# Routed feed-forward kernel: tile and expert numbers loaded into registers without the range comparison and assertion

## Chip, core and metric

One Trainium2 chip, one of its NeuronCores. The metric is the device time of one execution in microseconds (us), the median of several; smaller is better. TensorE is written PE, VectorE DVE, ScalarE ACT, GpSimd POOL and SyncE SP, as in the profile.

## What is computed

The input `x` is 32 batches of 128 tokens with 128 features. A self-attention whose two linear layers are modulated by a style vector per batch gives `h`; then each token goes to its two best of eight experts, and the weighted results are added, normalised and added to `x`:

```python
def modulated_linear(x, s, aff_w, aff_b, w, b):
    style = s @ aff_w.T + aff_b
    w_mod = w[None, :, :] * style[:, None, :]
    demod = jax.lax.rsqrt(jnp.sum(w_mod * w_mod, axis=2) + EPS)
    w_mod = w_mod * demod[:, :, None]
    return jnp.einsum('bni,boi->bno', x, w_mod) + b
...
# attention among the 16 heads of each token (q = k = v), then a second modulated_linear gives h
logits = h @ Wr.T + br
topk_vals, topk_idx = jax.lax.top_k(logits, 2)
topk_w = jax.nn.softmax(topk_vals, axis=-1)
for e in range(8):
    cw = jnp.sum(topk_w * (topk_idx == e), axis=-1)
    y = gelu(h @ W1[e].T + b1[e]) @ W2[e].T + b2[e]      # 128 -> 512 -> 128, float32
    out = out + cw[:, None] * y
z = out + h
result = x + layernorm(z) * ln_w + ln_b
```

All 4096 tokens have two experts each, so 8192 rows go through the expert layers.

## The kernel before

**Attention.** The 32 batches are worked on in C = 8 chunks of J = 4. For each chunk PE projects and transposes, DVE multiplies and reduces (`scores`, `attend`), ACT does exponents and scalings, PE gathers the heads and projects again (`gather_heads`, `project_out`, `outputs`), and DVE picks two experts for each token (`choose`) and works out a place for it (`place`).

**Routing.** The places lie in the DRAM table `xs`, divided into tiles of 128 rows; each tile belongs to one expert. POOL writes the tokens of a chunk there with eight indirect DMAs (`scatter`, L317). DVE keeps a table `slot_tab` with a tile number and an expert number for each piece of expert work, called a slot. There are K = 71 slots. Slot n may begin when its list is released: after the scatter of chunk 0 slot 0 is known, after each next chunk eight more, and after the last chunk (number 7) slots 49 to 70, that is 22 slots, at once.

**One slot.** SP (`load_slot`, L230 to L246) waits for the list and for the scatter (L233, L234), loads the tile number from `slot_tab` into a register (L237), starts the DMA of that tile's tokens into `xg` (L238), loads the expert number (L239) and starts the DMA of that expert's first weights into `w1b` or, for the late slots, into space that attention no longer needs (L246). PE transposes the tokens and loads the expert number into a register of its own (`tokens_in`, L809 to L815), does eight matmuls of the first layer (`up`, L825), and later eight of the second with a bias matmul (`down`, L839 and L841), whose weights lie in SBUF and are chosen with the register by `bass.ds(expert * ...)`, five such slices per slot. ACT copies the transposed tokens (L415), applies the gelu (L423) and scales the result (L431); POOL writes it to the DRAM table `yd` with an indirect DMA (`results_out`, L323).

**Order.** Each engine has its own order, written out by hand. On PE and ACT the slots are spread over the attention of later chunks by `places`: at place q come `tokens_in` of the next slot, `up` of this one and `down` of the one before. PE's `ranks` (L798 to L804), which DVE's `place` and so the next scatter need, stands after the fourth place of a chunk. On POOL the scatters of the last chunk stand between the `results_out` of earlier slots. On SP all 71 `load_slot` come one after the other, and behind them `results_in` (L254, L256), which reads the results of each chunk back: for the first seven chunks it waits for slots 0 to 62, for the last one for all 71. Then DVE adds, normalises (`combine`) and SP stores the output.

Of the kernel before, what the change touches and what calls it, by code (L numbers as in the profile page):

```python
# [19 lines left out]
def adaln_ffn(nc, x, xt, heads, small, w1s, w2t, norm, b2, out):  # L20
# [14 lines left out]
    E, Q = w2t.shape[1], w2t.shape[2]  # L35
# [26 lines left out]
    def home(n):  # L62

        r = release[n]
        return n - TOP * J * r + E - 1, r

    def chunk_of(r):

        return min(r, C - 1)
# [8 lines left out]
    TILES = E * CAP + E - 1  # L78
# [4 lines left out]
    with ExitStack() as ctx:  # L83
        def sb(name, shape, dt=f32):
            return ctx.enter_context(nc.sbuf_tensor(name, shape, dt))
# [60 lines left out]
        slot_tab = sb("slot_tab", [128, LISTS, 2], i32)  # L146
# [16 lines left out]
        def up_weights(n):  # L163

            if LATE <= n < LATE + len(late):
                return late[n - LATE], None
            m = n if n < LATE else n - len(late)
            return w1b[:, m % NB], m - NB
# [36 lines left out]
        with nc.Block() as block:  # L205
            @block.sync
            def _(sp):
                def load(dst, src, done):
                    sp.dma_start(dst, src).then_inc(done, 16)  # L209

                load(head_sb[:, :], heads, s["heads_in"])
                load(small_sb[:, :], small, s["small_in"])
                load(norm_sb[:, :], norm, s["norm_in"])
                load(b2_sb[:, :], b2, s["b2_in"])
                load(x_in[:, 1], xt[:, J:2 * J], xT_in[1])

                sp.wait_ge(s["fill_set"], 1)
                rows = fill[:, :, :].rearrange("p r f -> p (r f)")
                whole = xs.rearrange("(p r) f -> p (r f)", p=128)
                for n in range(0, TILES * W, FILL * W):  # L220
                    m = min(FILL * W, TILES * W - n)
                    load(whole[:, n:n + m], rows[:, 0:m], s["filled"])
                load(w2T[:, :, :, :], w2t, s["w2_in"])
                load(xall[:, :, :], x, s["res_in"])
                sp.wait_ge(s["b2_split"], 1)
                load(b2d, b2s[:, :, :], s["b2_kept"])
                sp.wait_ge(s["b2_kept"], 16)
                load(b2p[0:P, :, :], b2d.rearrange("e a f -> a e f"), s["b2_placed"])

                def load_slot(n):  # L230

                    p, r = home(n)
                    sp.wait_ge(s["slots_ready"], r + 1)  # L233
                    sp.wait_ge(scattered[chunk_of(r)], 16 * TOP * J)  # L234
                    if n >= NX:
                        sp.wait_ge(y_out[(n - NX) % NY], 16 * ((n - NX) // NY + 1))
                    tile = sp.value_load(slot_tab[p:p + 1, r, 1:2], min_val=0, max_val=TILES - 1)  # L237
                    load(xg[:, n % NX], xs[bass.ds(tile * 128, 128), :], xg_in[n % NX])  # L238
                    expert = sp.value_load(slot_tab[p:p + 1, r, 0:1], min_val=0, max_val=E - 1)  # L239
                    weights, used = up_weights(n)  # L240
                    if used is None:
                        sp.wait_ge(s["s_ready"], C)
                        sp.wait_ge(s["av_ready"], C * J)
                    elif used >= 0:
                        sp.wait_ge(s["h_ready"], used + 1)
                    load(weights, w1s[bass.ds(expert * F, F), :], w1_in[n % NX])  # L246

                def results_in(c):

                    if c == 0:  # L250
                        sp.wait_ge(s["o_ps"], J * (C + 1))
                    last = K if c == C - 1 else TOP * J * (C - 1) + E - 1
                    for u in range(NY):
                        sp.wait_ge(y_out[u], 16 * len(range(u, last, NY)))  # L254
                    rows = yd[c * 128 * J * TOP:(c + 1) * 128 * J * TOP, :]
                    load(yg[:, c], rows.rearrange("(p j t) f -> p j t f", j=J, t=TOP), y_in[c])  # L256

                def store(c):
                    sp.wait_ge(s["fin_ready"], c + 1)
                    load(out[:, c * J:c * J + J], res[:, c], s["out_done"])  # L260

                for n in range(K):
                    load_slot(n)
                for c in range(C):
                    results_in(c)
                for c in range(C):
                    store(c)
                for u in range(NY):
                    sp.wait_ge(y_out[u], 16 * len(range(u, K, NY)))
                sp.wait_ge(s["out_done"], 16 * C)  # L270
# [469 lines left out]
            def _(pe):  # L740
                PE = nc.tensor

                def transpose(dst, src, n=128):
                    return PE.transpose(dst, src, ident[0:n, 0:n])  # L744
# [62 lines left out]
                expert_of = {}  # L807

                def tokens_in(n):  # L809
                    p, c = home(n)  # L810
                    pe.wait_ge(xg_in[n % NX], 16 * (n // NX + 1))
                    if n:
                        pe.wait_ge(s["xgT_ready"], n)
                    transpose(pxg, xg[:, n % NX, 0:F]).then_inc(s["xg_ps"], 1)
                    expert_of[n] = pe.value_load(slot_tab[p:p + 1, c, 0:1], min_val=0, max_val=E - 1)  # L815

                def up(n):
                    u = n % 2
# [25 lines left out]
                def places(c, a, b):  # L844

                    for q in range(c * PLACES + a, c * PLACES + b):
                        if q + 1 in slot_at:
                            tokens_in(slot_at[q + 1])
                        if q in slot_at:
                            up(slot_at[q])  # L850
                        if q - 1 in slot_at:
                            down(slot_at[q - 1])
# [71 lines left out]
```

## Time and profile before

| | |
|---|---|
| median of 3 runs | 380.67 us (379.96 to 381.6) |
| the profiled execution | 381.71 us, its span 380.0 us |
| busy shares of the span | PE 69%, PE weight loads 62%, DVE 72%, ACT 58%, POOL 45% |
| chain that ended last | DVE 34%, PE 24%, issue 12%, SP's queue 10%, ACT 10%, DMA 5%, POOL 3% |
| mean granted clock of PE | 0.887 |

The span runs from the first to the last instruction of the profiled execution. The chain is the work that ended last, followed back from the end through what released each step; "issue" is time on it in which the engine waited for nothing that the profile shows. SP's own instructions are not counted as busy; they show in the chain as SPq. Instructions of PE's sequencer, such as register loads, show as PEldq or, in a gap before a matmul, as "issue".

### The profile page before, as it was taken

What the parts mean: (1) busy time and instruction counts of PE and PEld (TensorE: products, weight loads), DVE (VectorE), ACT (ScalarE), POOL (GpSimd) and SP (SyncE); (2) the same over time, 40 slices, a digit from 0 to 9 for tenths busy, and PEclk for the clock granted to TensorE, in tenths of its full rate; (3) what the DMA queues carried; (4) which work ended last, traced back from release to release, by engine and by line L of the source; (5) the groups of instructions that cost most, each with busy time, mean ns of one, the idle gap of its engine ahead of it and who ended that gap; (6) DMA issues with size and microseconds to landing.
All of it is one profiled execution on the core that took longest, in us unless ns stands there. A gap on an engine that the chain in (4) does not pass through costs nothing.

```text
span 380.0 us, 7562 instructions
## 1 busy us (share of the span) xinstructions
PE 263.6 (69%) x2022; PEld 235.0 (62%) x2022; DVE 272.3 (72%) x499; ACT 221.4 (58%) x649; POOL 171.3 (45%) x168
## 2 busy tenths in 40 slices
PE   4125724755759988988997997799787999891000
PEld 2005604645648986976995997698677888791000
DVE  3679999999999989988998995942900000019996
ACT  3342351454468599588689756748563676670632
POOL 6000008308408736855874872786773444443000
PEclk9999955866958999999999998999998999996555
DMA  6999994101156176136527515623755666686016
GB/s 239 405 420 415 412 423 191 43 35 37 54 149 170 44 181 167 48 88 165 128 64 169 155 50 121 170 74 93 186 147 141 172 167 167 158 265 257 31 34 187
DMA packets 35219, 62.90 MB, mean 166 GB/s; under 512 B 5389, under 2 KB 18911, under 8 KB 34923
## 3 DMA queue, kind: packets, MB, share of 16 engines
q1 hardware_dynamic: 29851, 52.11, 45.4%
q0 software_dynamic: 4320, 8.47, 6.3%
q10 hardware_dynamic: 1008, 1.84, 1.4%
q8 instruction: 19, 0.31, 0.4%
q14 instruction: 21, 0.17, 0.2%
HBM read 34.33 MB, written 28.52 MB: 165 GB/s over the span
## 4 chain that ended last, share of the span: by engine, by line
DVE 34%; PE 24%; issue 12%; SPq 10%; ACT 10%; DMA 5%; POOL 3%; ACTq 0%; POOLq 0%
DVE av L574 8%; PE pH L825 6%; DVE prod L538 5%; PE pY L839 5%; SPq L209 5%; DVE SF L540 4%; PE pO L771 4%; PE pZ L771 4%; SPq L237 3%; SPq L239 3%; DMA xg<-xs 2%; ACT h L423 2%; DVE kT L676 2%; POOL xs L317 2%; DVE av L673 1%
## 5 line engine op out<-in xcount | busy, mean ns | idle before, releaser
L317 POOL DMA_INDIRECT xs<-zrow,row_x x64 | 78.9, 1233 | 96.6 <-DVE zrow L605 78.0
L323 POOL DMA_INDIRECT yd<-yb,xg x71 | 86.6, 1220 | 77.1 <-ACT yb L431 53.8
L839 PE MATMUL pY<-w2T,h 128*128 x568 | 76.9, 279 | 6.6 <-ACT yb L431 4.4
L423 ACT ACTIVATE h<-pH,w1b 128x128 f32<-128x128 f32 x224 | 64.6, 380 | 23.6 <-PE pH L825 23.6
L839 PEld LDWEIGHTS pY<-w2T,h 128*128 128x128 f32 x568 | 70.6, 195 | 9.1 <-issue 9.1
L574 DVE TENSOR_TENSOR av<-pair 128x2048 f32<-128x2048 f32 x32 | 71.2, 2287 | 0.3
L825 PE MATMUL pH<-xgT,w1b 128*128 128x128 f32 x448 | 65.7, 293 | 7.2 <-issue 3.7
L825 PEld LDWEIGHTS pH<-xgT,w1b 128*128 128x128 f32 x448 | 58.5, 204 | 13.5 <-issue 10.9
L672 DVE TENSOR_TENSOR av<-av 128x512 f32<-128x512 f32 x8 | 5.3, 668 | 64.8 <-DMA av<-yd 64.6
L771 PE MATMUL pO<-ident,av 128*128 128x128 f32 x256 | 35.8, 301 | 8.5 <-DVE av L574 8.5
L538 DVE TENSOR_TENSOR prod<-pX,pair 128x4608 f32<-128x4608 f32 x8 | 39.6, 4952 | 2.8 <-ACT pair L376 2.8
L540 DVE TENSOR_REDUCE SF<-prod 128x576 f32<-128x4608 f32 x8 | 39.6, 4954 | 0.3
L771 PEld LDWEIGHTS pO<-ident,av 128*128 128x128 f32 x256 | 32.9, 157 | 9.8 <-issue 6.5
L771 PE MATMUL pZ<-ident,av 128*128 128x128 f32 x256 | 32.4, 282 | 0.0
L431 ACT ACTIVATE yb<-pY,xg 128x128 f32<-128x128 f32 x71 | 27.7, 390 | 4.9 <-PE pY L841 4.9
L771 PEld LDWEIGHTS pZ<-ident,av 128*128 128x128 f32 x256 | 30.3, 148 | 0.1
L744 PE MATMUL pG<-ident,xg 128*128 128x128 f32 x71 | 20.7, 292 | 10.9 <-DMA xg<-xs 7.3
L395 ACT ACTIVATE oT<-pO,style 128x128 f32<-128x128 f32 x16 | 5.9, 368 | 30.2 <-PE pO L771 30.2
L415 ACT COPY xgT<-pG 128x128 f32<-128x128 f32 x71 | 19.6, 276 | 5.3 <-PE pG L744 5.2
L494 ACT ACTIVATE av<-av,kT 128x128 f32<-128x128 f32 x32 | 12.5, 480 | 16.4 <-DVE kT L692 16.4
L754 PE MATMUL pX<-xT,small_sb 128*128 128x512 f32 x16 | 13.2, 923 | 11.4 <-DVE SF L540 11.2
L744 PEld LDWEIGHTS pG<-ident,xg 128*128 128x128 f32 x71 | 10.1, 142 | 17.6 <-DMA xg<-xs 9.3
(135 smaller groups left out, 364.9 us busy)
## 6 DMA issues: line engine op xcount, KB each, us to landing
xs<-fill SPq DMA_DIRECT2D x21, 780.0 KB, 13.2
w1b<-in_w1s_dram SPq DMA_DIRECT2D x56, 258.0 KB, 2.9
xg<-xs SPq DMA_DIRECT2D x71, 65.0 KB, 2.4
av<-yd SPq DMA_DIRECT2D x8, 512.0 KB, 6.9
prod<-in_w1s_dram SPq DMA_DIRECT2D x8, 258.0 KB, 2.8
w2T<-in_w2t_dram SPq DMA_DIRECT2D x1, 2048.0 KB, 24.9
xall<-in_x_dram SPq DMA_DIRECT2D x1, 2048.0 KB, 28.9
out_dram<-av SPq DMA_DIRECT2D x8, 256.0 KB, 2.2
```

The costliest lines, as they stand in the source:

```text
L317: GP.indirect_dma_start(xs, index, zrow[:, c * J + j, t, :], None).then_inc(scattered[c], 16)
L323: GP.indirect_dma_start(yd, index, yb[:, n % NY, :], None, bounds_check=C * 128 * J * TOP - 1, oob_is_err=False).then_inc(y_out[n % NY], 16)
L415: A.copy(xgT[:, n % 2], pxg).then_inc(s["xgT_ready"], 1)
L423: last = A.activation(h[:, n % 2, q], pH[n % 2][:, 128 * q:128 * q + 128], ACT.Gelu, bias=weights[:, FF + q:FF + q + 1])
L431: A.activation(yb[:, n % NY], py, ACT.Copy, scale=xg[:, n % NX, F + 1:F + 2]).then_inc(s["y_ready"], 1)
L538: link(V.tensor_tensor(out=prod[:, :, :, :], in0=tiles(pX).unsqueeze(2).broadcast_to([128, J, R, F]), in1=window(c % 2, 0, J, R), op=ALU.m ...
L540: V.tensor_reduce(out=SF[:, :, 0, :, 0:R].rearrange("p j h s -> p j s h"), in_=prod[:, :, :, :].rearrange("p j r (h d) -> p j r h d", d=D) ...
L574: V.tensor_tensor(out=av[:, j].rearrange("p s (h d) -> p s h d", d=D), in0=p, in1=v, op=ALU.mult).then_inc(s["av_ready"], 1)
L744: return PE.transpose(dst, src, ident[0:n, 0:n])
L771: last = PE.matmul(tiles(pOZ[j % 2])[:, j], av[:, j, d], ident[:, :], start=d == 0, stop=d == H - 1, is_transpose=True)
L825: last = PE.matmul(pH[u][:, 128 * q:128 * q + 128], weights[:, 128 * q:128 * q + 128], xgT[:, u], start=True, stop=True)
L839: PE.matmul(py, h[:, u, q], w[:, bass.ds(expert * (Q * F) + q * F, F)], start=q == 0, stop=False)
```

## The change

The three loads of a slot lose their bounds; nothing else is touched.

```diff
-                    tile = sp.value_load(slot_tab[p:p + 1, r, 1:2], min_val=0, max_val=TILES - 1)
+                    tile = sp.value_load(slot_tab[p:p + 1, r, 1:2])
                     load(xg[:, n % NX], xs[bass.ds(tile * 128, 128), :], xg_in[n % NX])
-                    expert = sp.value_load(slot_tab[p:p + 1, r, 0:1], min_val=0, max_val=E - 1)
+                    expert = sp.value_load(slot_tab[p:p + 1, r, 0:1])
...
                     transpose(pxg, xg[:, n % NX, 0:F]).then_inc(s["xg_ps"], 1)
-                    expert_of[n] = pe.value_load(slot_tab[p:p + 1, c, 0:1], min_val=0, max_val=E - 1)
+                    expert_of[n] = pe.value_load(slot_tab[p:p + 1, c, 0:1])
```

## Rows read from the trace of the kernel before

**Rows 1.** The page's chain that ended last, shares of the span by engine.
```profile
DVE 34%; PE 24%; issue 12%; SPq 10%; ACT 10%; DMA 5%; POOL 3%; ACTq 0%; POOLq 0%
```
**Rows 2.** Stages: from:to, length; busy us (count) by engine; clock, DMA share, GB/s.
```profile
121.00:242.00 121.00, 107.92 (x910) 99.58 (x907) 110.28 (x171) 93.65 (x270) 76.18 (x61) 0.99 0.46 118
...
284.30:335.80 51.50, 45.22 (x362) 41.85 (x363) 0.00 (x0) 31.42 (x120) 21.63 (x22) 0.97 0.63 162
```
**Rows 3.** Chain of waits around 285 us: start us, length us, what.
```profile
281.89 2.36 DMA xs<-zrow,row_x
...
284.31 0.27 SPq L237
...
284.61 0.15 SPq L237
...
284.88 0.05 SPq L209
...
285.70 0.15 SPq L239
...
285.97 0.02 SPq L243
```
**Rows 4.** Chain of waits around 336 us.
```profile
335.67 0.03 SPq L254
...
336.11 4.03 DMA av<-yd
```
**Rows 5.** Lines 237 and 815, whole span: ns min/median/max, first and last start us.
```profile
L237 SPq FUSED_REGOPS  x71: 152/152/178, 72.4 to 333.7; - x71
L237 SPq SEQ_ASSERT  x71: 18/18/37, 72.6 to 333.9; - x71
...
L815 PEldq FUSED_REGOPS  x71: 146/151/165, 76.7 to 337.3; - x71
```
**Rows 6.** Weight loads of PE in the last slots; in brackets idle before.
```profile
287.00 0.14 PEld L744 LDWEIGHTS pG<-ident,xg 128*128 128x128 f32 x1 [3.64 <-DMA xg<-xs]
...
290.93 0.14 PEld L744 LDWEIGHTS pG<-ident,xg 128*128 128x128 f32 x1
...
292.89 0.14 PEld L744 LDWEIGHTS pG<-ident,xg 128*128 128x128 f32 x1
...
297.13 0.14 PEld L744 LDWEIGHTS pG<-ident,xg 128*128 128x128 f32 x1
297.60 0.97 PEld L825 LDWEIGHTS pH<-xgT,pair 128*128 128x128 f32 x8 [0.33 <-issue]
...
299.49 0.14 PEld L744 LDWEIGHTS pG<-ident,xg 128*128 128x128 f32 x1
```
**Rows 7.** The same engine at the very end of the slots.
```profile
337.56 0.14 PEld L744 LDWEIGHTS pG<-ident,xg 128*128 128x128 f32 x1
```
**Rows 8.** POOL in order of time: the result scatters of slots 68 and 70.
```profile
341.00 1.44 POOL L323 DMA_INDIRECT yd<-yb,xg  x1 [0.97 <-ACT yb L431]
...
344.76 0.98 POOL L323 DMA_INDIRECT yd<-yb,xg  x1 [0.42 <-issue]
```
**Rows 9.** The tile av from 335 us on: ns min/median/max, first and last start.
```profile
L672 DVE TENSOR_TENSOR av<-av x8: 658/659/694, 340.2 to 361.4; 128x512 f32<-128x512 f32 x8
...
L209 SPq DMA_DIRECT2D av<-yd x8: 319/324/777, 336.1 to 349.4; - x8
```
**Rows 10.** Chain of waits around 200 us.
```profile
200.60 0.47 issue
201.07 1.02 PE pH L825 x7
```
**Rows 11.** Weight loads of PE where the slots of chunk 5's list begin.
```profile
231.75 0.14 PEld L744 LDWEIGHTS pG<-ident,xg 128*128 128x128 f32 x1 [1.85 <-DMA xg<-xs]
232.56 1.78 PEld L825 LDWEIGHTS pH<-xgT,w1b 128*128 128x128 f32 x8 [0.68 <-ACT xgT L415]
```

**Rows 12.** Waits over the whole span: engine, line, releaser: us, times, longest us.
```profile
PEld pH L825 <- issue: 13.5, 34, 0.7
```

## The prediction

> **What bounds the kernel now.** I read the page's chain of waits first: no engine has more than 34% of it, but SP, which computes nothing, has 10%, and 12% is "issue" [rows 1]. Then the busy times by stage. From 121 to 242 us PE is busy for 107.92 of 121 us; between 284.3 and 335.8 us DVE does nothing (0.00), ACT works for 31.42 of 51.5 us and POOL for 21.63 [rows 2]. That second stretch is the one to look at, since DVE's closing work waits for it.
>
> The chain shows who sets its length. The last scatter lands at 284.25 us (281.89 + 2.36), SP loads the first tile number at 284.31 [rows 3], and it has issued the 22 slots of the last list at 335.67, when the wait of `results_in` is reached [rows 4]. That is 51.36 us, 2.335 us a slot. The first read of results starts at 336.11, takes 4.03 us, and DVE's closing chain begins [rows 4]; it waits for nothing of PE after that as long as the eighth read is in time. So SP's instruction stream is on the path, slot after slot, from 284.31 to 336.11 us.
>
> PE is close behind. It transposes the tokens of slot 50 at 290.93 and those of slot 70 at 337.56: 20 slots in 46.63 us, 2.33 each [rows 6, 7], the same pace because it is fed at that pace. Where it is not held up a slot takes 1.96 us (290.93 to 292.89). Where its sequencer is late, it has a gap of 0.33 us marked "issue" between the transpose and the first layer, and the slot takes 2.36 (297.13 to 299.49) [rows 6]. The register load stands in just that place of PE's order.
>
> **What is removed, and its price.** On SP, from the comparison's start to the next instruction that stays: 284.61 to 284.88 for the tile number, 285.70 to 285.97 for the expert, 0.27 us each [rows 3]. Of this the comparison itself is 152 ns and the assertion 18 [rows 5]; the rest is the time between instructions. Two a slot: 0.54 us. On PE the comparison has 151 ns [rows 5], so I take 0.27 us there as well, an estimate from SP's rows. Nothing is added by the diff. What the trace cannot show is how the address is worked out once the number has no known bound. The two ends: an operation on a register as long as the comparison (152 ns more for each slice), or one that needs no more than now (0). I take 0, since the values are multiplied and added exactly as before; the other end is in the rivals.
>
> The Trainium skill speaks against the gain: DMA: Bandwidth & Descriptors, section "Latency and other measured facts", gives a `tensor_load` a floor of about 600 ns. If this were the time before the register can be used, the address would wait for it with or without the comparison. Here the load takes 0.27 us and the comparison, which needs the value, starts 0.30 us after the load's start (284.31 to 284.61) [rows 3]; so the trace does not agree, and by the page the sum would be about 0.
>
> **The last list (from 284.31 on).** SP: 51.36 - 22 x 0.54 = 39.48 us for 22 slots, 1.795 a slot; with the same 0.44 us to the first read (335.67 to 336.11) it could start 39.92 us after 284.31, where it is 51.80 now. But then the results of slots 0 to 62 must have landed. Slot 62's is written after PE's transposes for slot 64. Slot 49's transpose waited 3.64 us for its tokens and slot 50's came at 290.93 [rows 6], 6.62 after 284.31; SP's first load is now 0.27 shorter: 6.35. From there PE is fed every 1.795 us and needs 1.96; I take 2.0, as a few gaps stay until the tokens are well ahead: 14 slots, 28.0, so 34.35 for slot 64. From a transpose to the result scatter two slots back it takes 3.44 us (slot 70's transpose 337.56, slot 68's scatter 341.00) [rows 7, 8]: 37.79. A scatter lands in 2.36 us where little else is in flight [rows 3]: about 40.2. In the worst case it is as slow as slot 70's, which starts at 344.76 and releases the last read at 349.4 [rows 8, 9], 4.6 us with seven reads of 512 KB in the way: 42.4. I take 40.25, the later of 39.92 and 40.2. The first read starts 51.80 - 40.25 = **11.5 us** earlier, and PE is the bound there, though by little.
>
> What is late next: the eighth read. Slot 70's transpose comes at 34.35 + 6 x 2.0 = 46.35, its scatter 7.20 later (337.56 to 344.76) at 53.55, the read can start 4.6 later at 58.2. DVE reaches that chunk 21.2 us after its first (340.2 to 361.4) [rows 9], at 40.25 + 4.03 + 21.2 = 65.5. That leaves 7.3 us for a read whose first kind takes 4.03. So DVE's chain keeps its length and the 11.5 us come through. The cover for PE's own register load is its backlog of matmuls: with it gone, 0.27 a slot would show.
>
> **Before the last list.** Between 121 and 242 us the chain runs through PE and ACT. At each chunk's start PE transposes tokens that came late, its queue is empty, and the register load shows in full: 0.47 us of "issue" before the matmuls at 201.07 [rows 10]. This stands four times in the chain, once a chunk, the last at 232.56; and once more at the start of the stretch that leads to the last scatter. Behind each stand `ranks` and DVE's `place`, which the next scatter needs. 5 x 0.27 = 1.35 us. At 231.75 the transpose also waits for tokens (1.85 us idle) [rows 11], whose DMA SP issues behind one load: 0.27. Sum **1.6 us**. Other gaps of this kind (34 in all, 13.5 us [rows 12]) I cost at nothing: there PE waits soon after for ACT or DVE anyway. The two ends: 0, if the parallel way over POOL's scatters holds the chunks where they are, and 34 x 0.27 = 9.2 us if every gap were on the path.
>
> **Sum.** 11.5 + 1.6 = 13.1 us. The profiled execution took 381.71 us, 1.71 more than its span of 380.0 and 1.04 more than the median of 380.67; it would take 368.6, and the median **367.6 us**.
>
> **Rivals.**
> 1. PE takes SP's place at today's pace. For it: PE is at 2.33 us a slot now and many of its slots have a gap. Against it: the gaps are the removed work, and 1.96 has been reached [rows 6]. Slot 64's transpose at 6.35 + 14 x 2.33 = 38.97, the result landed at 44.8 (5.8 later): 7.0 instead of 11.5, in all 8.6, 372.1 us. A longer address operation comes to the same: 2 x 0.152 = 0.30 of SP's 0.54 a slot is lost, 22 x 0.24 = 5.3, in all 6.9 and 373.8 us at that end.
> 2. More comes free. The matmuls at 232.56 take 1.78 us for eight instead of the 0.97 of [rows 6], after 1.85 us of idleness [rows 11], and the second layer behind them the same; if tokens come early enough that the clock stays up there, 1.6 us are saved, and with SP's 39.92 as the bound at the end: 11.9 + 1.6 + 1.6 = 15.1, 365.6 us.
> 3. Nothing moves, 380.7 us: the register is not usable sooner, so each address waits out what the comparison filled. Against it stands the start of the comparison at 0.30 us [rows 3]. This is what the skill's floor named above would do.
> 4. Slower: the check goes not with the load but comes back at each place where a number without bounds cuts a slice. On SP there are two slices for two loads, no difference. On PE there are five (four of the second layer's weights, one of the bias): 5 x 0.27 - 0.27 = 1.08 us more a slot, 3.04 instead of 1.96, against 2.33 now. Over 20 slots 14.2 us, and more in the middle: 394.9 us or above. It decides from the third checked slice on (3 x 0.27 - 0.27 = 0.54, where 0.37 are free). For it: something must keep an address in range. Against it: the slices are cut today without a check of their own.
>
> **Chances.** Forecast 0.65, with a range of its own from 365.9 to 369.8; rival 1 0.14; rival 2 0.11; rival 3 0.05; rival 4 0.05. What a measurement can tell from no change is about 0.5%, 1.9 us. Faster 0.65 + 0.14 + 0.11 = 0.90, same 0.05, slower 0.05. The range takes in rival 1 to its first price and rival 2 with 1.6 us more of the middle's upper end: 364.0 to 372.3.
>
> **What would show it.** Lines 237, 239 and 815 have a load and no other register instruction. SP's loads of tokens in the last list stand 1.8 us apart; PE's transposes 2.0 with few gaps marked "issue". From SP's first load there to the first read of results 40 us. DVE's closing chain, from its first addition at 340.2 now to the end, keeps its length, with no wait inside. The scatter that ends last comes 1.6 us earlier. I am wrong if the reads wait for results long after SP has issued its last slot, if DVE waits for the eighth read, or if register operations show up at the lines of the slices.

## The result, and the profile after

The changed kernel takes **397.07 us** (median of 4 runs, 395.61 to 397.73) where the kernel before takes 380.31 (4 runs, 379.45 to 381.6): a ratio of 1.0432, 95% interval [1.0387, 1.0477]. It is slower by 4.3%; 367.6 us had been forecast, so the sign was wrong. A run that took over 1.5% longer than the fastest of its kernel is left out of every median in this document, which touches experiment 4 alone (four of its ten runs). The profiled execution of after took 395.61 us with a span of 393.9, 13.9 more than the one before.

The page's chain of waits by engine and then by line, to be held against [rows 1]:

```profile
PE 53%; DVE 26%; ACT 10%; issue 8%; DMA 2%; ACTq 0%; POOLq 0%; SPq 0%
PE pY L839 19%; PE pH L825 15%; DVE av L574 7%; DVE prod L538 5%; PE pZ L771 4%; PE pO L771 4%; DVE SF L540 4%; PE pY L841 2%; PE pG L744 2%; ACT L423 2%; DVE av L698 1%; ACT pair L390 1%; ACT L390 1%; ACT h L423 1%; DVE SF L556 1%
```

SP has gone from 10% to 0%. But PE has gone from 24% to 53%, and its largest line is 839, the second layer, whose matmuls the diff does not touch. So the next view is that of the lines: what does each engine's sequencer (the suffix q) execute there? Instructions by line, ns min/median/max, first and last start in us, to be held against [rows 5]:

```profile
L237 SPq TENSOR_LOAD <-slot_tab x71: 262/266/474, 71.7 to 333.4; - x71
...
L209 SPq FUSED_REGOPS  x142: 46/46/55, 72.2 to 335.3; - x142
...
L815 PEldq TENSOR_LOAD <-slot_tab x71: 298/305/493, 75.7 to 359.4; - x71
...
L839 PEldq FUSED_REGOPS  x568: 37/108/186, 87.3 to 367.6; - x190
L839 PEldq SEQ_ASSERT  x284: 18/18/24, 87.5 to 367.5; - x142
...
L841 PEldq FUSED_REGOPS  x142: 37/105/173, 89.1 to 368.0; - x142
L841 PEldq SEQ_ASSERT  x71: 18/18/18, 89.4 to 368.0; - x71
```

Lines 237 and 815 have lost their comparison and assertion. Lines 839 and 841 have gained them: 284 assertions are four a slot (71 slots), one for each slice of the second layer's weights, and 71 more stand at the bias. Each comes with two register operations, a long one of 173 ns (186 at most) and one of 37, where the slice had one operation of 46 ns in the kernel before:

```profile
L839 PEldq FUSED_REGOPS  x284: 46/46/51, 87.1 to 342.6; - x142
```

At line 209, where SP issues its transfers from the numbers it has loaded, there is no assertion and the operation still takes 46 ns. The 71 checks of PE's load have become 355 checks at its slices; the 142 checks of SP are gone for good.

What that does to a slot, in the order of PE's weight loads (start us, length us, engine, line, operation; idle before in brackets), to be held against [rows 6]:

```profile
320.91 0.14 PEld L744 LDWEIGHTS pG<-ident,xg 128*128 128x128 f32 x1
321.48 0.97 PEld L825 LDWEIGHTS pH<-xgT,prod 128*128 128x128 f32 x8 [0.43 <-issue]
322.37 0.81 PEld L839 LDWEIGHTS pY<-w2T,h 128*128 128x128 f32 x6
323.39 0.30 PEld L839 LDWEIGHTS pY<-w2T,h 128*128 128x128 f32 x2 [0.21 <-issue]
323.81 0.10 PEld L841 LDWEIGHTS pY<-b2p,ones_b 128*128 128x128 bf16 x1
323.92 0.14 PEld L744 LDWEIGHTS pG<-ident,xg 128*128 128x128 f32 x1
```

From transpose to transpose it is now 3.01 us; from slot 50 to slot 70 it is 2.963 a slot (59.26 us over 20). No transfer and no other engine stands in the brackets, only "issue": once before the first layer, where the register load of 0.3 us stands, and once inside the second, where the sequencer has not got the next address ready. How far apart the addresses come is seen in line 839 of this slot alone, 321.5 to 323.5 us:

```profile
L839 PEldq FUSED_REGOPS  x8: 37/105/173, 321.6 to 323.3; - x8
L839 PEldq SEQ_ASSERT  x4: 18/18/18, 321.9 to 323.2; - x4
```

Four assertions in 1.3 us: two steps of 0.42 and one of 0.51 (the long register operations begin at 321.636, 322.059, 322.482 and 322.996). Over all 71 slots the median step is 0.42.

Then the stages (from:to, length; busy us and count of PE, PEld, DVE, ACT, POOL; granted clock, DMA share, GB/s), the same middle stretch and the last list, to be held against [rows 2]:

```profile
121.00:242.00 121.00, 112.10 (x874) 98.67 (x874) 105.14 (x153) 88.73 (x258) 72.53 (x57) 1.00 0.39 109
...
294.60:348.20 53.60, 49.37 (x325) 40.53 (x326) 0.00 (x0) 30.10 (x110) 18.70 (x20) 1.00 0.61 159
```

In the same 121 us PE does 874 matmuls instead of 910, and its busy time has risen from 107.92 to 112.10. The busy time is no sign of more work done: on the page the matmuls of line 839, whose addresses come late, take 299 ns in the mean where they took 279 before.

The end of the chain (start us, length us, what), and the tile of results, to be held against [rows 9]:

```profile
366.40 1.84 PE pY L839 x8
...
368.89 0.49 issue
369.60 2.13 DMA yd<-yb,xg
371.86 3.43 DMA av<-yd
```

```profile
L209 SPq DMA_DIRECT2D av<-yd x8: 319/328/527, 348.2 to 371.9; - x8
L672 DVE TENSOR_TENSOR av<-av x8: 657/660/693, 351.7 to 375.3; 128x512 f32<-128x512 f32 x8
```

The first read starts at 348.2, the eighth only at 371.9, 23.7 us later (13.3 before). DVE's closing additions now span 23.6 us instead of 21.2: the chain at the end runs through PE's last slot and its result, not through DVE.

Where the 13.9 us of span came from, by these marks: the last scatter begins at 292.36 us instead of 281.89 (**+10.5**); from there to the first read it is 55.84 instead of 54.23 (+1.6); from the read to DVE's first addition 3.51 instead of 4.05 (-0.5); DVE's closing part 42.17 instead of 39.81 (**+2.4**, the wait for the eighth read). In sum +14.0, within rounding.

### The profile page after: what moved, and what is told of

The parts are those of the page before. It is cut to its first block, busy times and chain, and to the rows that moved or that the text cites. A ratio compares the mean times of both kernels' runs of the same rounds, so it can differ in the third digit from the quotient of the medians.

```text
span 393.9 us, 7846 instructions
## 1 busy us (share of the span) xinstructions
PE 292.8 (74%) x2022; PEld 245.1 (62%) x2022; DVE 273.1 (69%) x499; ACT 224.8 (57%) x649; POOL 170.0 (43%) x168
## 4 chain that ended last, share of the span: by engine, by line
PE 53%; DVE 26%; ACT 10%; issue 8%; DMA 2%; ACTq 0%; POOLq 0%; SPq 0%
PE pY L839 19%; PE pH L825 15%; DVE av L574 7%; DVE prod L538 5%; PE pZ L771 4%; PE pO L771 4%; DVE SF L540 4%; PE pY L841 2%; PE pG L744 2%; ACT L423 2%; DVE av L698 1%; ACT pair L390 1%; ACT L390 1%; ACT h L423 1%; DVE SF L556 1%
## 5 line engine op out<-in xcount | busy, mean ns | idle before, releaser
L323 POOL DMA_INDIRECT yd<-yb,xg x71 | 85.2, 1200 | 103.1 <-ACT yb L431 79.5
L839 PE MATMUL pY<-w2T,h 128*128 x568 | 97.6, 299 | 10.1 <-ACT yb L431 6.0
L839 PEld LDWEIGHTS pY<-w2T,h 128*128 128x128 f32 x568 | 78.6, 193 | 25.1 <-issue 16.2
L825 PE MATMUL pH<-xgT,w1b 128*128 128x128 f32 x448 | 64.7, 290 | 5.1 <-issue 4.2
L825 PEld LDWEIGHTS pH<-xgT,w1b 128*128 128x128 f32 x448 | 57.3, 200 | 12.8 <-issue 12.8
L431 ACT ACTIVATE yb<-pY,xg 128x128 f32<-128x128 f32 x71 | 26.7, 377 | 25.8 <-PE pY L841 25.7
L771 PE MATMUL pO<-ident,av 128*128 128x128 f32 x256 | 34.8, 295 | 7.6 <-DVE av L574 7.6
L771 PE MATMUL pZ<-ident,av 128*128 128x128 f32 x256 | 31.2, 276 | 0.0
L771 PEld LDWEIGHTS pZ<-ident,av 128*128 128x128 f32 x256 | 28.8, 143 | 0.1
L754 PE MATMUL pX<-xT,small_sb 128*128 128x512 f32 x16 | 13.1, 914 | 11.4 <-DVE SF L540 11.2
L841 PE MATMUL pY<-b2p,ones_b 128*128 x71 | 16.2, 229 | 0.2
L494 ACT ACTIVATE av<-av,kT 128x128 f32<-128x128 f32 x32 | 12.5, 480 | 5.6 <-DVE kT L692 5.6
## 6 DMA issues: line engine op xcount, KB each, us to landing
xs<-fill SPq DMA_DIRECT2D x21, 780.0 KB, 13.3
xall<-in_x_dram SPq DMA_DIRECT2D x1, 2048.0 KB, 29.2
```

What stands on the lines that cost most here:

```text
L323: GP.indirect_dma_start(yd, index, yb[:, n % NY, :], None, bounds_check=C * 128 * J * TOP - 1, oob_is_err=False).then_inc(y_out[n % NY], 16)
L431: A.activation(yb[:, n % NY], py, ACT.Copy, scale=xg[:, n % NX, F + 1:F + 2]).then_inc(s["y_ready"], 1)
L771: last = PE.matmul(tiles(pOZ[j % 2])[:, j], av[:, j, d], ident[:, :], start=d == 0, stop=d == H - 1, is_transpose=True)
L825: last = PE.matmul(pH[u][:, 128 * q:128 * q + 128], weights[:, 128 * q:128 * q + 128], xgT[:, u], start=True, stop=True)
L839: PE.matmul(py, h[:, u, q], w[:, bass.ds(expert * (Q * F) + q * F, F)], start=q == 0, stop=False)
L841: PE.matmul(py, ones_b[:, :], bias[:, bass.ds(expert * F, F)], start=False, stop=True).then_inc(s["y_ps"], 1)
```

## The experiments

All kernels have the changed kernel's text but for the lines shown. Times are medians; ratios are to the kernel before, run on the same chip in the same session (381.72 us for the first four, 381.99 for the next four, 381.13 for the last). The ratios are those on record; they differ by up to 0.4% from the quotient of the medians given here.

**1. Only SP's two loads without bounds.** Line 815 gets its bounds back.

```diff
-                    expert_of[n] = pe.value_load(slot_tab[p:p + 1, c, 0:1])
+                    expert_of[n] = pe.value_load(slot_tab[p:p + 1, c, 0:1], min_val=0, max_val=E - 1)
```

> Only SyncE's two loads lose their bounds; TensorE's load keeps them. Theory A (the loss is all TensorE's: each of the five slices cut with a number without bounds now carries its own comparison and assertion, about 0.30 us of TensorE's sequencer each): no checked slice is left, SyncE still issues a slot every 1.79 us in the last list, TensorE needs 2.0 to 2.1, the first read of results comes about 11 us earlier than before: 368 to 371 us. Theory B (the loss comes from SyncE's faster feed, by DMAs that collide or by PE's clock): at least as slow as the kernel before, 381 to 397 us.

Measured: 372.76 us (372.03 to 374.76), ratio 0.9772 [0.9708, 0.9835]. SP's half alone is a gain of 9.0 us, and ends 1.8 us above the band expected: SP issues a slot every 1.93 us in the last list and PE takes 2.15 (slots 50 to 70), where 1.79 and 2.0 to 2.1 were expected. The mechanism on SP is right.

**2. Only PE's load without bounds.** Lines 237 and 239 get theirs back.

```diff
-                    tile = sp.value_load(slot_tab[p:p + 1, r, 1:2])
+                    tile = sp.value_load(slot_tab[p:p + 1, r, 1:2], min_val=0, max_val=TILES - 1)
...
-                    expert = sp.value_load(slot_tab[p:p + 1, r, 0:1])
+                    expert = sp.value_load(slot_tab[p:p + 1, r, 0:1], min_val=0, max_val=E - 1)
```

> Only TensorE's load loses its bounds; SyncE keeps its checks and 2.33 us a slot. Theory A: TensorE's sequencer needs 2.96 us a slot, slower than SyncE either way, so the time is that of the whole change or up to 1.5 us more: 396 to 399 us. Theory B (SyncE's faster feed): as before, 379 to 382 us.

Measured: 397.76 us (396.95 to 398.6), ratio 1.0419 [1.0358, 1.0479], the same as the whole change (1.0432 [1.0387, 1.0477]). All of the loss is PE's; and with PE this slow, SP's 9 us are worth nothing.

**3. The bounds told, nothing checked.** The number loaded by PE carries its range as a statement, so neither the load nor the slices check it.

```diff
-                    expert_of[n] = pe.value_load(slot_tab[p:p + 1, c, 0:1])
+                    expert_of[n] = pe.value_load(slot_tab[p:p + 1, c, 0:1]).with_bounds(min_val=0, max_val=E - 1)
```

> All three loads without comparison and assertion, as in the change, but TensorE's number is told its bounds (0 to 7) without a check at run time, so its slices need none. Theory A: the five slices are one register operation each again; 2.0 us a slot on TensorE, 1.79 on SyncE; the forecast of the prediction holds, 366 to 369.5 us, 0.5 to 2 us under the kernel where only SyncE's loads change. Theory B: 381 to 397 us, like the whole change.

Measured: **367.79 us** (366.16 to 368.7), ratio 0.9631 [0.9569, 0.9693]. This is the kernel that the prediction had in mind (367.6). It is 5.0 us faster than experiment 1, where 0.5 to 2 were expected: PE's own check at the load was worth more than I had put on it. Its lines 815 and 839, and its slots in PE's weight loads:

```profile
L815 PEldq TENSOR_LOAD <-slot_tab x71: 297/304/488, 76.3 to 325.9; - x71
...
L839 PEldq FUSED_REGOPS  x284: 46/46/46, 87.3 to 332.1; - x142
```

```profile
304.20 0.14 PEld L744 LDWEIGHTS pG<-ident,xg 128*128 128x128 f32 x1
304.37 0.97 PEld L825 LDWEIGHTS pH<-xgT,prod 128*128 128x128 f32 x8
305.25 0.97 PEld L839 LDWEIGHTS pY<-w2T,h 128*128 128x128 f32 x8
306.15 0.10 PEld L841 LDWEIGHTS pY<-b2p,ones_b 128*128 128x128 bf16 x1
306.26 0.14 PEld L744 LDWEIGHTS pG<-ident,xg 128*128 128x128 f32 x1
```

One short operation a slice, no assertion, no bracket, 2.06 us from transpose to transpose: the two gaps of the changed kernel are gone with the checks. The same slot's addresses in line 839, 305.0 to 306.3 us:

```profile
L839 PEldq FUSED_REGOPS  x4: 46/46/46, 305.1 to 305.5; - x4
```

Four in 0.4 us; the median step over all slots is 0.124. A checked slice thus costs the sequencer 0.30 us more. The chain of waits ahead of and behind the last list:

```profile
276.53 2.27 DMA xs<-zrow,row_x
278.86 0.27 SPq L237
279.31 1.77 DMA xg<-xs
...
317.74 3.04 DMA yd<-yb,xg
...
320.93 4.74 DMA av<-yd
```

The first read follows a result's landing (slot 62's, 317.74 + 3.04) and not SP's last slot: PE is the bound there, though by little (SP's last slot is issued by 319.68, the result lands at 320.78), as the prediction had it. The transfer of tokens begins 0.45 us after the start of the register load from which its address comes. The floor of about 600 ns that the Trainium skill gives a `tensor_load` (DMA: Bandwidth & Descriptors, "Latency and other measured facts") is therefore not what this wait costs here; nothing of rival 3 is seen.

**4. Three of five slices checked.** The bounds are told for the last weight slice and the bias.

```diff
+                    held = expert.with_bounds(min_val=0, max_val=E - 1)
...
-                        PE.matmul(py, h[:, u, q], w[:, bass.ds(expert * (Q * F) + q * F, F)], start=q == 0, stop=False)
+                        PE.matmul(py, h[:, u, q], w[:, bass.ds((expert if q < 3 else held) * (Q * F) + q * F, F)], start=q == 0, stop=False)
...
-                    PE.matmul(py, ones_b[:, :], bias[:, bass.ds(expert * F, F)], start=False, stop=True
+                    PE.matmul(py, ones_b[:, :], bias[:, bass.ds(held * F, F)], start=False, stop=True
```

> As the kernel with told bounds, but three of the second layer's four slices are cut with the number without bounds, so three slices of five are checked. Theory A with the price of 0.30 us a checked slice: TensorE's sequencer needs 2.96 - 2 x 0.30 = 2.36 us a slot, so the last list lasts about as long as before (2.33) and the stretch before it is up to 4 us longer than with none: 373 to 379 us, roughly six tenths of the way up from none to five at most. A rival, that one check is as bad as five because the assertion drains TensorE's queue: 390 us or above.

Measured: 384.73 us (381.08 to 385.62, 6 runs), ratio 1.0121 [1.0088, 1.0155]. A miss: three checks cost 16.9 us over experiment 3, not 5 to 11. I had expected 2.36 us a slot and up to 4 us more ahead of the last list; the trace, of the fastest of these executions (381.08 us), has 2.62 a slot (slots 50 to 70), and the last scatter begins 8.7 us later than in experiment 3 (285.20 and 276.53). PE's weight loads show what is not hidden:

```profile
322.48 0.64 PEld L840 LDWEIGHTS pY<-w2T,h 128*128 128x128 f32 x4
323.33 0.52 PEld L840 LDWEIGHTS pY<-w2T,h 128*128 128x128 f32 x4 [0.22 <-issue]
...
324.20 0.97 PEld L825 LDWEIGHTS pH<-xgT,prod 128*128 128x128 f32 x8 [0.17 <-issue]
```

The sequencer falls behind in the second layer, and the next slot's register load, which stands behind it, then comes late as well.

**5. One slice checked.** As 4, with one condition changed.

```diff
+                        PE.matmul(py, h[:, u, q], w[:, bass.ds((expert if q < 1 else held) * (Q * F) + q * F, F)], start=q == 0, stop=False)
```

> As the kernel with told bounds, but the first of the second layer's four slices is cut with the number without bounds: one checked slice of five. Theory C (every check costs the same, a straight line from 367.8 with none over 385.5 with three to 397 with five, 5.9 us each): 372 to 375.5 us. Theory D (TensorE's sequencer has spare time, so the first check hides behind the eight matmuls of the first layer): 367 to 370 us and 2.0 to 2.1 us a slot in the last list.

Measured: 373.63 us (372.67 to 374.42), ratio 0.9774 [0.9739, 0.9809], inside theory C's band and above theory D's. Why the one check does not hide is seen in a slot of the last list. First ACT's scaling of the result before, which frees the bank of the second layer, then the wait of PE's sequencer for it (start 300.5), then the weight loads:

```profile
300.10 0.37 ACT L431 ACTIVATE yb<-pY,xg 128x128 f32<-128x128 f32 x1
```

```profile
L837 PEldq EVENT_SEMAPHORE  x1: 51/51/51, 300.5 to 300.5; - x1
```

```profile
299.98 0.97 PEld L825 LDWEIGHTS pH<-xgT,pair 128*128 128x128 f32 x8
301.17 0.97 PEld L840 LDWEIGHTS pY<-w2T,h 128*128 128x128 f32 x8 [0.22 <-issue]
```

The sequencer passes the wait 0.04 us after the end of `yb` (300.47), as in each of the 20 slots from 50 to 69, here and in experiment 3. By then five of the first layer's eight matmuls have started; the check starts only now and outlasts the rest.

**6. Two slices checked.**

```diff
+                        PE.matmul(py, h[:, u, q], w[:, bass.ds((expert if q < 2 else held) * (Q * F) + q * F, F)], start=q == 0, stop=False)
```

> Two checked slices of five. Theory C (straight line): 378 to 381 us. Theory D (one hides, from the second on each stands between the matmuls): 370 to 375 us, 2.2 to 2.3 us a slot in the last list, where three took 2.62 and five 2.96.

Measured: 377.9 us (377.08 to 380.09), ratio 0.9907 [0.9872, 0.9942], 0.1 us under theory C's band and well above theory D's.

**7. Only the bias's slice checked.** All four weight slices use `held`, the bias `expert`.

```diff
+                        PE.matmul(py, h[:, u, q], w[:, bass.ds(held * (Q * F) + q * F, F)], start=q == 0, stop=False)
```

> One checked slice of five, but the last one, that of the bias. Theory C: 372 to 375.5 us, as with the first slice checked. Theory D: the place decides; this check stands after the four slices, ahead of the next tokens' transpose and register load, with nothing of the first layer left to hide it: 2 us or more above the kernel with the first slice checked.

Measured: 372.28 us (370.18 to 372.65), ratio 0.9729 [0.9686, 0.9773]. It does not differ from experiment 5: one check costs about the same as the first of a slot or the last. With none, one, two, three and five checks the kernel takes 367.8, 373.6, 377.9, 384.7 and 397.1 us: steps of 5.8, 4.3, 6.8 and twice 6.2 (the kernel before differs by 1.7 us between these sessions). That is nearly a straight line of 5.9 us a check ((397.07 - 367.79) / 5), with no free part at its start. In the last list a slot takes 2.06, 2.18, 2.43, 2.62 and 2.96 us (slots 50 to 70), 0.12 to 0.25 us more for a check. Fully on the path, 71 times the 0.30 us that a checked slice costs the sequencer would be 21 us; a bit over a quarter of it reaches the end.

**8. Is it the assertion, or the sequencer's time?** Bounds told, so no check; each slice's address takes three register operations instead of one, which give the same number.

```diff
+                    def longer(v, q):
+                        for m in range(3):
+                            a = 3 + 8 * q + m
+                            v = ((v + a) * 2 - 2 * a) >> 1
+                        return v
...
+                        PE.matmul(py, h[:, u, q], w[:, bass.ds(longer(expert, q) * (Q * F) + q * F, F)], start=q == 0, stop=False)
...
+                    PE.matmul(py, ones_b[:, :], bias[:, bass.ds(longer(expert, Q) * F, F)], start=False, stop=True
```

> Bounds told and no comparison or assertion anywhere, but each of the five slices works its address out with more register arithmetic that gives the same number: three register instructions a slice, none of them an assertion. Theory E (what counts is the time that TensorE's sequencer is held at each slice, whatever the instructions do): with a step of s us from slice to slice, where the unchecked one has 0.124 and the checked one 0.424, the time is 367.8 + 29.3 x (s - 0.124) / 0.30 us within 4; for s between 0.35 and 0.6 that is 390 us or more. Theory F (it is the assertion that costs, for instance because it drains the queue): under 378 us.

Measured: 407.5 us (407.14 to 408.29), ratio 1.0675 [1.0638, 1.0711]. The second layer's line in this kernel:

```profile
L846 PEldq FUSED_REGOPS  x852: 51/97/127, 87.1 to 378.9; - x171
...
  issue: 31.2, 106
```

Three operations a slice, no assertion, and a loss larger than that of the change; what ended PE's idleness ahead of the second layer is "issue", 31.2 us over 106 times. The median step from slice to slice, 0.42 us with the check and 0.124 without, is 0.475 here, and the time goes with it. So the sequencer's time for a slice is enough for such a loss, without any assertion; that the assertion causes it by stopping the engine in some way of its own (theory F, under 378 us) has fallen. With a step of 0.475 theory E's band is 398.1 to 406.1 us; the time came out 1.4 us above it.

**9. PE's register load earlier.** Experiment 3, with the load ahead of the wait for the tokens, so that it is not in the place where its lateness shows.

```diff
+                    pe.wait_ge(s["slots_ready"], c + 1)
+                    expert_of[n] = pe.value_load(slot_tab[p:p + 1, c, 0:1]).with_bounds(min_val=0, max_val=E - 1)
...
-                    expert_of[n] = pe.value_load(slot_tab[p:p + 1, c, 0:1]).with_bounds(min_val=0, max_val=E - 1)
```

> As the kernel with told bounds, with the same instructions on TensorE save one wait more: the register load now stands ahead of the wait for the slot's tokens instead of between their transpose and the first layer (and waits for the slot table itself). Theory E (the register work costs where the sequencer has nothing queued behind it): about 0.35 us of load comes off the way between transpose and first layer, at five chunk starts and in some slots of the last list: 363 to 366.5 us, and no gap marked issue ahead of the first layer at the chunk starts. Rival (the load is hidden already once the checks are gone): 367 to 369 us.

Measured: 366.39 us (365.61 to 368.24), ratio 0.9609 [0.9571, 0.9646]. The gaps marked "issue" before the first layer (6.7 us in 20 pieces in experiment 3) have shrunk to 1.8 us in 6 pieces, but the interval overlaps with that of experiment 3 (0.9631 [0.9569, 0.9693]). The time lies at the upper end of theory E's band. Whether the 1.4 us are a gain stays open, and the trace shows why there is so little to gain: at a chunk's start the gap of 0.35 us ahead of the first layer is gone, but one of 0.33 stands ahead of the second instead (the first block is experiment 3, the second experiment 9):

```profile
229.90 0.97 PEld L825 LDWEIGHTS pH<-xgT,w1b 128*128 128x128 f32 x8 [0.35 <-issue]
230.84 0.97 PEld L839 LDWEIGHTS pY<-w2T,h 128*128 128x128 f32 x8
```

```profile
229.42 0.97 PEld L826 LDWEIGHTS pH<-xgT,w1b 128*128 128x128 f32 x8
230.72 0.97 PEld L840 LDWEIGHTS pY<-w2T,h 128*128 128x128 f32 x8 [0.33 <-issue]
```

Over the span the gaps marked "issue" ahead of the second layer have grown from 11.4 us in 8 pieces to 13.8 in 12. Experiments 3 and 9 are both faster than the kernel before and the changed one.

## Why the prediction was wrong

**The step that failed** is the one on the address: "I take 0, since the values are multiplied and added exactly as before; the other end is in the rivals." The arithmetic is indeed the same, but the trace of after shows a comparison and an assertion beside it at each of PE's five slices. The bounds given at the load did two things: they were checked there, and they let the slices go unchecked. Rival 4 had this mechanism and a price of 394.9 us or above (3.04 us a slot; 2.963 measured). I gave it 0.05 because "the slices are cut today without a check of their own". That row was no evidence: they had none *because* the load had told the range, and the same row would stand there under either theory. Experiment 3, where the range is told without a check, takes all 29.3 us back. All three signs that the prediction named for being wrong are there: the first read starts at 348.20, 12.5 us after SP has issued its last slot (335.75), DVE waits for the eighth read, and register operations show up at lines 839 and 841.

**Rival 4's threshold held; the thought that the first check hides did not.** Against the pace before, with its 0.37 us a slot free, rival 4 let the loss begin "from the third checked slice on": two checks leave the kernel faster than before (0.9907 [0.9872, 0.9942]), three make it 1% slower (1.0121 [1.0088, 1.0155]). But against experiment 3 every check costs, the first as well (experiments 5 to 7). The checks stand behind the second layer's wait for the release of its bank by ACT's `yb`, so the sequencer cannot work them off ahead of time; and what it loses there makes the next slot's register load late, where the prediction had seen the 0.33 us gap. That gap is now there more often: over the whole span 13.5 us in 34 pieces before [rows 12], and after, with line 839 beside it (9.1 us in 6 pieces before):

```profile
PEld pH L825 <- issue: 18.6, 54, 0.5
...
PEld pY L839 <- issue: 16.2, 28, 4.0
```

**Where rival 4's sum was right for other reasons.** It put 14.2 us into the last list. Measured there are +1.6 to the first read and +2.4 at the eighth; +10.5 stand before it. In the last list the first read had been held by SP, and its relief pays for most of PE's lateness; "DVE's chain keeps its length" failed, since the eighth read comes 10.4 us later behind the first than it did (23.7 less 13.3), where the rows of before give it 8.0 of cover (361.4 - 349.4 - 4.03 [rows 9]). In the middle the last scatters of chunks 3 to 7 start 2.3, 4.9, 7.7, 8.0 and 10.5 us later: each chunk's slots of PE stand ahead of the ranking on which the next scatter depends. Between experiment 3 and the changed kernel, which differ by the checks alone, the last scatter moves by 15.8 us (276.53 to 292.36) and the first read by 27.3 (320.93 to 348.20): over half of what the checks cost stands before the last list.

**SP's step was right.** Nothing came back at SP's slices, and in experiment 3 SP issues a slot every 1.87 us (1.795 forecast), in experiment 1 every 1.93. Together SP's 9.0 us (experiment 1) and PE's own check of 5.0 (372.76 - 367.79) are 13.9 us, where the sum said 13.1.

**Sizes inside that sum, from experiment 3.** From the last scatter's start to the first read 9.8 us were saved, where 11.5 had been forecast: PE takes 29.2 us for the 14 slots from 50 to 64 and not 28.0 (1.2), and slot 62's result lands in 3.04 us, not 2.36 (0.7). The read took 4.74 us and not 4.03. Before the last list 5.4 us were saved and not 1.6; the nearest end for this had been the 9.2 of all gaps. So that experiment 3 comes within 0.2 us of the forecast is in part luck: 1.7 and 0.7 us less than forecast stand against 3.8 more. A part of the 5.4 us is rival 2's: the matmuls at 232.56 that took 1.78 us after 1.85 us of idleness [rows 11] take 0.97 in experiment 1, where PE has stood idle for 1.04. PE's weight loads there, and two windows around the place, the first of the kernel before, the second of experiment 1 (columns as above):

```profile
230.90 0.14 PEld L744 LDWEIGHTS pG<-ident,xg 128*128 128x128 f32 x1 [1.04 <-issue]
231.68 0.97 PEld L825 LDWEIGHTS pH<-xgT,w1b 128*128 128x128 f32 x8 [0.64 <-issue]
```

```profile
231.70:237.00 5.30, 4.74 (x33) 4.57 (x34) 1.92 (x5) 2.52 (x10) 1.13 (x1) 0.68 0.67 145
```

```profile
228.00:236.00 8.00, 6.66 (x64) 6.06 (x62) 6.02 (x31) 7.23 (x18) 3.10 (x4) 1.00 0.72 191
```

The granted clock was 0.68 there before, a mean over stretches at 1.2 and at 2.4 GHz, and 1.00 (2.4 GHz) in experiment 1. Experiment 1, in which PE keeps its own check, has 1.6 of the 5.4 us (its last scatter begins at 280.27), and has them from this place: its first scatter of chunk 5 starts 0.04 us earlier than before, that of chunk 6 2.4. How the other 3.7 us divide between the clock and the gaps was not taken apart.

## What to carry to other kernels

A range given at a register load is paid for once and spares every later slice; taken away, the check moves to each use, and a number used in five slices costs five checks. Where the range is certain, tell it without having it checked, and look at every line that uses the number, not at the load alone. An absence in the trace before ("the slices have no check") says nothing about a change that removes its reason; and a sequencer's extra 0.3 us is hidden only in part by an engine's queue of matmuls when it stands behind a wait in the same slot (0.12 to 0.25 us of each 0.30 showed here).

## What the runs showed of the hardware that was not expected

A checked slice costs PE's sequencer 0.30 us more (0.42 instead of 0.124 from one slice's address to the next), although the comparison, the assertion and the shorter operation have 173, 18 and 37 ns: about 0.2 us of what a slice then takes lies between the instructions. Three plain register operations with 97 ns as the median cost more than the check did (0.475 from slice to slice). SP's slices of DRAM in the issue of a DMA got no check from a number without range, PE's slices of SBUF did; whether the memory or the engine makes the difference was not tried. And PE's busy time rises (112.10 from 107.92 us of 121) while it does fewer matmuls (874 from 910): it is no measure of an engine that its own sequencer holds up.
